# A two-layer decoder on one core: linear attention's sums in column tiles, a new first attention at the start, and another order of the work

## The chip, the core and the metric

The kernel runs on one core of a Trainium2 chip. A core has a matrix engine (TensorE; PE in the profile, its weight loads PEld), VectorE (DVE), ScalarE (ACT), GpSimd (POOL) and SyncE (SP), which here issues all DMAs. The metric is the device time of one execution in microseconds (us).

## The reference

Sixteen sequences `x` of 128 tokens by 256 features pass two decoder layers; every step is `x = layernorm(x + step(x))`. The six steps of one sequence:

```python
x = _layernorm(x + _L0_attn_ref(...))    # causal self-attention, 16 heads of 16
x = _layernorm(x + _L0_xattn_ref(...))   # causal attention to the context, no projections
x = _layernorm(x + _L0_ffn_ref(...))     # 16 experts mixed into one q, k, v; attention; o_proj
x = _layernorm(x + _L1_attn_ref(...))    # causal self-attention, 4 key heads
x = _layernorm(x + _L1_xattn_ref(...))   # linear attention to the context
x = _layernorm(x + _L1_ffn_ref(...))     # gated MLP with LoRA experts, top 2
```

The linear attention, where most of the change lies:

```python
q_prime = jax.nn.relu(jnp.einsum('bhnd,fd->bhnf', q, Wqf))
kv = jnp.einsum('bhnf,bhne->bhfe', k_prime, v)
qkv = jnp.einsum('bhmf,bhfe->bhme', q_prime, kv)
qk_sum = jnp.einsum('bhmf,bhf->bhm', q_prime, jnp.sum(k_prime, axis=2))[..., None]
out = qkv / (qk_sum + 1e-08)
```

## The kernel before

All weights stay on the chip; each sequence passes five stages: A (both attentions of layer 0), M (the mixture of experts), C (keys and values of the linear attention, from the context), B (self-attention and linear attention of layer 1), F (the gated MLP). Several sequences are under way at once. What each engine does, and in which order, is written out by hand in text tables, one per engine: `HEAD_*` for the first sequences, `ORDER_*` for a period that repeats, `TAIL_*` for the end. An entry `B7 nd@4` in `ORDER_PE` is step `nd` of stage B for the sequence whose number is the period's less 7, with PSUM bank 4. The engines agree through semaphores; a step waits for what it reads, and everything behind it on its engine waits with it.

Steps that the text names: on PE `B fq` (features of the queries), `B nd` (numerators and denominators, L817), `B oT` (turns the averaged result, L569), `B pj4` (output projection), `A sc0`/`A sc1` (scores of the two attentions), `A pv0`/`A pv1` (values summed, L604), `M e.0` to `M e.7` (experts, L699), `B xT`, `F rT`, `M wT` (turned inputs). On DVE `mk` and `mx` (mask, maximum), `tp` (the probabilities turned in 32x32 blocks, L1192, in two halves of five), `rr` (sums inverted and spread), `xt` and `ct` (the new sequence's inputs turned), `B o4` (numerators over denominators). On ACT `ex` (exponentials), `fr` (features of the queries, L1015), `B oc4` (copies the turned result). `nd` computes tokens on the partitions, 34 columns for each of 8 pairs of heads: 32 numerators and 2 denominators. A block `pre` ahead of everything loads constants and the first inputs and prepares `simn` (the router's matrix, each column divided by its norm) and `bvT` (a turned bias).

The SP queue's order before the tables begin is this (in `pre` the inputs of sequence 0 were issued):

```python
moe_weights()
context_weights()
for stage, turn, step, part in periods(HEAD_SP, ORDER_SP, TAIL_SP):
```

Of the kernel before, what the change touches and what calls it, by code (L numbers as in the profile page):

```python
# [51 lines left out]
ORDER_PE = """
M6 pT@7 | A5 xT@2 | B7 nd@4 | M6 ao@3 | A5 sc1@5721 | C6 v@3 | B7 oT@4 | M6 o.0@0 | M6 o.1 | B7 pj4@7 | M6 o.2
M6 o.3 | F7 xT@5 | C6 fk@2314 | F7 r@50 | C6 kv@2 | B6 xT@4 | F7 b.0@7 | F7 b.1@1 | F7 b.2@3 | B6 q@7 | B6 v@4
A5 pv1@1 | B6 k@5 | A5 oT@1 | F7 rT@6 | F7 b.3@5 | A4 q@2 | F7 l.0@4 | F7 l.1@6 | F7 l.2@1 | B6 sc@7403 | A4 v@6
M5 xT@1 | F7 b.4@7 | M5 lg@2 | F7 l.3@6 | A4 k@1 | F7 l.4@2 | F7 d.0@40 | F7 d.1 | F7 d.2 | M5 wT@1 | F7 b.5@6
F7 l.5@3 | M5 wb@7152 | F7 d.3 | F7 d.4 | F7 d.5 | A4 sc0@7361 | M5 e.0@4 | M5 e.1 | M5 e.2 | M5 e.3 | B6 rT@6
M5 e.4 | B6 pv@1 | M5 e.5 | A4 rT@7 | B6 pj@2 | M5 e.6 | M5 e.7 | A4 pv0@1 | B6 xT4@3 | M5 qkT@6 | A4 pj@1 | B6 q4@4
M5 s@7 | F7 z | B6 fq@3421 | C5 k@6
"""  # L60
TAIL_PE = """
M13 pT@7 | A14 xT@4 | B12 nd@0 | A14 sc1@1542 | M13 ao@7 | B12 oT@3 | C13 v@0 | B12 pj4@7 | M13 o.0@1 | M13 o.1
M13 o.2 | M13 o.3 | C13 fk@2650 | F12 xT@4 | F12 b.0@7 | F12 b.1@5 | F12 b.2@1 | F12 r@64 | B13 xT@6 | B13 q@6
C13 kv@0 | A14 pv1@6 | B13 v@5 | B13 k@6 | A14 oT@2 | F12 rT@7 | A15 q@3 | F12 b.3@5 | F12 l.0@4 | F12 l.1@6
F12 l.2@1 | B13 sc@7420 | M14 xT@6 | A15 v@3 | A15 k@7 | M14 lg@1 | F12 l.3@6 | F12 l.4@2 | F12 d.0@40 | F12 d.1
F12 b.4@1 | F12 b.5@5 | F12 d.2 | M14 wT@3 | F12 l.5@7 | M14 wb@1623 | F12 d.3 | F12 d.4 | F12 d.5 | A15 sc0@7652
M14 e.0@4 | F12 z | M14 e.1 | M14 e.2 | M14 e.3 | M14 e.4 | B13 rT@6 | B13 pv@5 | M14 e.5 | M14 e.6 | B13 pj@6
M14 e.7 | A15 rT@2 | A15 pv0@5 | M14 qkT@4 | B13 xT4@2 | A15 pj@6 | B13 q4@5 | C14 k@7 | B13 fq@6234 | M14 s@5
A15 xT@1 | B13 nd@3 | M14 pT@1 | A15 sc1@4602 | M14 ao@5 | B13 oT@1 | C14 v@3 | B13 pj4@4 | M14 o.0@1 | M14 o.1
M14 o.2 | M14 o.3 | C14 fk@1620 | F13 xT@7 | F13 b.0@3 | F13 b.1@1 | F13 r@74 | F13 b.2@6 | C14 kv@3 | B14 xT@0  # L70
B14 q@1 | A15 pv1@0 | B14 v@2 | F13 rT@5 | B14 k@3 | A15 oT@7 | F13 l.0@1 | F13 l.1@2 | F13 l.2@6 | B14 sc@5304
F13 l.3@2 | M15 xT@1 | F13 b.3@6 | M15 lg@3 | F13 b.4@5 | F13 d.0@07 | F13 d.1 | F13 l.4@1 | F13 d.2 | M15 wT@2
F13 b.5@3 | F13 l.5@6 | M15 wb@5231 | F13 d.3 | F13 d.4 | F13 d.5 | M15 e.0@3 | M15 e.1 | M15 e.2 | M15 e.3 | M15 e.4
B14 rT@5 | M15 e.5 | B14 pv@1 | M15 e.6 | B14 pj@4 | M15 e.7 | F13 z | B14 xT4@2 | M15 qkT@4 | B14 q4@6 | M15 s@2
C15 k@3 | M15 pT@0 | B14 fq@4257 | M15 ao@6 | C15 v@1 | B14 nd@4 | M15 o.0@7 | B14 oT@6 | M15 o.1 | C15 fk@2540
B14 pj4@6 | M15 o.2 | M15 o.3 | F14 xT@2 | C15 kv@6 | F14 r@50 | B15 xT@7 | B15 q@5 | B15 v@2 | B15 k@7 | F14 rT@4
F14 b.0@1 | F14 b.1@4 | F14 l.0@5 | B15 sc@7203 | F14 b.2@4 | F14 l.1@5 | F14 l.2@1 | F14 l.3@4 | F14 l.4@5
F14 d.0@61 | F14 b.3@3 | F14 l.5@0 | F14 b.4@3 | F14 b.5@2 | F14 d.1 | F14 d.2 | B15 rT@7 | B15 pv@3 | B15 pj@4
F14 d.3 | F14 d.4 | F14 d.5 | B15 xT4@3 | B15 q4@7 | B15 fq@7054 | F14 z | B15 nd@7 | B15 oT@3 | B15 pj4@4 | F15 xT@5
F15 r@67 | F15 b.0@1 | F15 b.1@4 | F15 b.2@2 | F15 b.3@5 | F15 b.4@4 | F15 rT@2 | F15 b.5@6 | F15 l.0@3 | F15 l.1@7  # L80
F15 l.2@0 | F15 l.3@1 | F15 l.4@7 | F15 l.5@3 | F15 d.0@02 | F15 d.1 | F15 d.2 | F15 d.3 | F15 d.4 | F15 d.5 | F15 z
"""
# [1431 lines left out]
```

## Time and profile before

| | |
|---|---|
| three runs | 1336.77, 1337.76, 1339.54 us; median 1337.76 |
| profiled execution | 1335.51 us, of which the span of the profile is 1333.7 us |
| busy, share of the span | PE 1219.1 us (91%), DVE 1001.4 (75%), ACT 713.0 (53%), POOL 457.9 (34%) |
| chain that ended last | PE 86%, DVE 7%, ACT 3%, SP's queue 2%, issue 2% |

The span is not even. From about 236 us to 1065 us it repeats every 75.16 us; ahead of that the pipeline fills, behind it it empties. So a stretch is read by itself: in the repeated part from the time between the same steps of two periods, at the two ends from the chain of waits. In a timeline a row gives start, length, engine, line, operation, and in brackets how long the engine stood idle before it and who released it.

### The profile page before, as it was taken

The page shows a single profiled execution, that of the slowest core. Times are in us where ns is not written, and L with a number is a line of the kernel's source. Part 1 is how long each engine was busy: PE and PEld are TensorE (multiplying, and loading weights), DVE is VectorE, ACT ScalarE, POOL GpSimd, SP SyncE. Part 2 cuts the span into 40 slices and gives each one's busy share as a digit, 9 for nine tenths or more (in the row PEclk, how much of TensorE's full clock was granted, in tenths as well). Part 3 has the DMA queues.
Part 4 walks back from the last instruction along what each step waited for, and adds up shares of the span by engine and source line. Part 5 has one row for each costly group of instructions (what it writes and reads, how often), then busy time and mean ns, then how long its engine had stood idle before and what let it go on. Part 6 is the DMA issues. An engine that isn't in the chain of part 4 may idle for free.

```text
span 1333.7 us, 26088 instructions
## 1 busy us (share of the span) xinstructions
PE 1219.1 (91%) x9434; PEld 942.9 (71%) x9434; DVE 1001.4 (75%) x2231; ACT 713.0 (53%) x2575; POOL 457.9 (34%) x581
## 2 busy tenths in 40 slices
...
DMA packets 60031, 27.87 MB, mean 21 GB/s; under 512 B 45952, under 2 KB 57984, under 8 KB 59904
## 3 DMA queue, kind: packets, MB, share of 16 engines
...
q14 instruction: 50, 0.41, 0.1%
...
## 4 chain that ended last, share of the span: by engine, by line
PE 86%; DVE 7%; ACT 3%; SPq 2%; issue 2%; POOL 0%; DMA 0%; DVEq 0%; ACTq 0%; POOLq 0%
PE ps L699 25%; PE ps L727 8%; PE ps L584 7%; PE ps L856 7%; PE ps L578 7%; PE ps L866 6%; PE ps L594 4%; PE ps L604 4%; DVE probsT L1192 4%; PE ps L876 4%; PE ps L569 3%; PE ps L879 3%; PE ps L817 2%; SPq L471 2%; PE ps L687 1%
## 5 line engine op out<-in xcount | busy, mean ns | idle before, releaser
L699 PE MATMUL ps<-wmoe,m_wx 128*128 128x384 f32 x1024 | 345.4, 491 | 0.1
L699 PEld LDWEIGHTS ps<-wmoe,m_wx 128*128 128x128 f32 x1024 | 192.1, 191 | 127.5 <-issue 7.4
L1192 DVE STREAM_TRANSPOSE probsT<-a_probs 32x512 f32<-32x512 f32 x320 | 224.4, 701 | 8.7 <-ACT a_probs L948 2.7
L1109 POOL TENSOR_TENSOR m_wx<-m_wbc,m_xT 128x512 f32<-128x512 f32 x128 | 161.8, 1269 | 189.1 <-PE ps L699 173.5
L948 ACT ACTIVATE a_probs<-a_probs,a_nmax 128x128 f32<-128x128 f32 x512 | 197.2, 388 | 13.7 <-DVE a_nmax L1180 13.7
L1131 POOL TENSOR_TENSOR f_gu<-f_gu 128x384 f32<-128x384 f32 x96 | 94.0, 998 | 132.4 <-ACT f_gu L1032 132.4
L727 PE MATMUL ps<-wmo,m_wbc 128*128 128x256 f32 x512 | 115.7, 380 | 0.0
L1084 POOL TENSOR_TENSOR a_ve<-a_mv,eps 128x1 f32<-128x1 f32 x32 | 6.1, 189 | 319.0 <-DVE a_mv L1166 319.0
L1192 DVE STREAM_TRANSPOSE probsT<-b_probs 32x512 f32<-32x512 f32 x160 | 112.3, 702 | 2.2
L727 PEld LDWEIGHTS ps<-wmo,m_wbc 128*128 128x128 f32 x512 | 96.0, 190 | 12.7 <-POOL m_wbc L1116 0.2
L856 PE MATMUL ps<-f_xT,wgu 128*128 128x128 f32 (+1 forms) x768 | 100.4, 282 | 4.8 <-ACT f_gu L1027 3.8
L1174 DVE TENSOR_TENSOR a_probs<-ps,mask 128x512 f32<-128x512 f32 x128 | 84.2, 683 | 26.3 <-PE ps L594 26.0
L948 ACT ACTIVATE b_probs<-b_probs,b_nmax 128x128 f32<-128x128 f32 x256 | 99.0, 389 | 0.4
L856 PEld LDWEIGHTS ps<-f_xT,wgu 128*128 128x128 f32 (+1 forms) x768 | 91.9, 188 | 10.1 <-ACT f_gu L1027 4.2
L948 ACT ACTIVATION_READ_ACCUMULATOR a_probs<-a_probs,a_nmax 128x1 f32 x512 | 96.6, 189 | 0.0
L866 PE MATMUL ps<-f_rm,wb 128*128 128x256 f32 (+1 forms) x384 | 94.2, 383 | 0.7 <-DVE f_rm L1368 0.7
L1116 POOL TENSOR_TENSOR m_wbc<-m_wbc,m_aoT 128x512 f32<-128x512 f32 x64 | 79.6, 1273 | 37.8 <-ACT m_aoT L941 37.8
L977 ACT ACTIVATE m_qkv<-ps 128x128 f32<-128x128 f32 x16 | 4.4, 277 | 161.1 <-PE ps L699 161.1
L1180 DVE TENSOR_REDUCE a_nmax<-a_probs 128x4 f32<-128x512 f32 x128 | 83.7, 678 | 1.4
L1376 DVE TENSOR_TENSOR f_gu<-ps,f_gu 128x512 f32<-128x512 f32 x96 | 65.7, 685 | 23.2 <-PE ps L866 17.0
L866 PEld LDWEIGHTS ps<-f_rm,wb 128*128 128x128 f32 (+1 forms) x384 | 65.6, 181 | 10.6 <-DVE f_rm L1368 1.2
L876 PE MATMUL ps<-f_gu,wad 128*128 128x256 f32 x192 | 61.3, 401 | 1.2 <-POOL f_gu L1131 1.2
...
## 6 DMA issues: line engine op xcount, KB each, us to landing
...
```

The lines of the kernel that those rows point to most:

```text
L578: mm = nc.tensor.matmul(b[:, m * P:(m + 1) * P], w[:, c, o + m * P:o + (m + 1) * P], src[:, c, :], start=(c == 0), stop=(c == KC - 1))
L584: mm = nc.tensor.matmul(b[:, 0:n], src[:, c, :], w(c), start=(c == 0), stop=(c == KC - 1))
L699: mm = nc.tensor.matmul(b[:, 0:3 * H0], M.wx[:, n % RING, j * P:(j + 1) * P], wmoe[:, c, G * g + j, :], start=(n == 0 and j == 0), stop=(n ...
L727: mm = nc.tensor.matmul(b[:, 0:D], M.wbc[:, g, j * P:(j + 1) * P], wmo[:, G * g + j, :], start=(g == 0 and j == 0), stop=(g == G - 1 and j ...
L856: mm = nc.tensor.matmul(b[0:w, m * P:(m + 1) * P], wgu[:, c, o:o + w], F.xT[:, c, :], start=(c == 0), stop=(c == KC - 1))
L866: mm = nc.tensor.matmul(b[0:w, m * 2 * P:(m + 1) * 2 * P], wb[:, o:o + w], xam[:, m, :, :], start=True, stop=True)
L876: mm = nc.tensor.matmul(ha[:, 0:2 * P], wad[0:w, f, :], g3(f)[:, 1:3, :], start=(f == 0), stop=(f == FC - 1))
L948: a = nc.scalar.activation(p, p, ACT.Exp, bias=S.nmax[:, 4 * j + n:4 * j + n + 1], accum_out=S.rsum[:, h:h + 1])
L1109: nc.gpsimd.tensor_tensor(M.wx[:, n % RING, :].rearrange("p (j t) -> p j t", j=G), M.wbc[:, g, :].rearrange("p (j t) -> p j t", j=G), M.xT ...
L1131: nc.gpsimd.tensor_tensor(g3(f), g3(f), u3(f), ALU.mult).then_inc(F.h_sb, 1)
L1174: nc.vector.tensor_tensor(S.probs[:, j, :].rearrange("p (h k) -> p h k", h=4), bank(step, j)[:, :].rearrange("p (h k) -> p h k", h=4), mas ...
L1192: v = nc.vector.transpose(probsT[cols, :, :].rearrange("p g (h q) -> p (g h) q", q=P)[:, :, rows], S.probs[rows, :, :].rearrange("p g (h k ...
```

## The change

1. `B nd` is computed turned. The masked sums (`kvb`) and a second tile (`kdb`) in which each head's denominator is repeated over its 16 columns are the stationary operand, 32 columns wide, and the features are streamed: 8 matmuls for the denominators in one bank, 8 for the numerators in another, four side by side in column tiles. `B oT` and `B oc4` go. The old `B o4` is split: `B i4` adds 1e-8 to 256 columns and inverts them, `B o4` multiplies.
2. The turned probabilities of sequence 0 (stage A) and of sequence 15 (stage B) are made by pairs of banks, 10 blocks of 8x32 columns twice, so that the first half needs only half the exponentials.
3. The preparation of `simn` and `bvT` leaves `pre` and is put into steps of stages A and M of sequence 0. The weights of M and of the context are issued behind the loads of sequence 1's turned inputs.
4. All tables are new. The repeated part is 10 periods, not 12, and the last four sequences are written out.

```diff
-FROM, TO = 7, 19
+FROM, TO = 7, 17
 HEAD_SP = """
-A0 lq | A0 lc | A1 lq | A0 lx | A1 lc | A2 lq | A1 lx | A2 lc | A3 lq | A2 lx | C0 lm | C1 lm | A3 lc | C2 lm
+A0 lq | A0 lc | A1 lq | A0 lx | A1 lc | C0 lm | A2 lq | A1 lx | A2 lc | A3 lq | A2 lx | A3 lc | A4 lq | C1 lm | C2 lm
...
                             load(blocks(A.cq, b), quadrants(ctx_in, A.turn)[b, :, :, :, :], A.cq_ld)
+                    if A.turn == 1:
+                        moe_weights()
+                        context_weights()
...
-                moe_weights()
-                context_weights()
                 for stage, turn, step, part in periods(HEAD_SP, ORDER_SP, TAIL_SP):
...
                 def b_num():
                     pe.wait_ge(B.fq_sb, nth(B.fq_sb, G))
                     pe.wait_ge(C.kv_sb, B.turn + 1)
-                    b = opened("B nd", B.o4_sb, 1)
-                    for m in range(NP):
-                        c, g = m // G, m % G
-                        mm = nc.tensor.matmul(b[:, ND * m:ND * (m + 1)], fq[:, g, c * P:(c + 1) * P], C.kvb[:, m, :], start=True, stop=True)
+                    den, num = opened("B nd", B.den_sb, 1, 0), opened("B nd", B.oc_sb, 1, 1)
+                    for b, kv in ((den, C.kdb), (num, C.kvb)):
+                        for c in range(KC):
+                            for g in range(G):
+                                mm = nc.tensor.matmul(b[32 * g:32 * g + 32, c * P:(c + 1) * P], kv[:, G * c + g, :],
+                                                      fq[:, g, c * P:(c + 1) * P], start=True, stop=True,
+                                                      tile_position=(0, 32 * g), skip_group_check=True)
                     mm.then_inc(B.num_ps, 1)
-
-                def b_o4_turned():
-                    pe.wait_ge(B.o4_sb, nth(B.o4_sb, 1))
-                    turned(opened("B oT", B.oc_sb, 1), B.o4, B.o4_ps)
...
                 def probs_turned(S, k, half):
-                    dve.wait_ge(S.prob, nth(S.prob, G * (k + 1)))
+                    alone = (S is A and S.turn == 0) or (S is B and S.turn == SEQS - 1)
+                    dve.wait_ge(S.prob, nth(S.prob, G * k + 2 * half + 2 if alone else G * k + G))
...
-                    for a, b in LOWER[5 * half:5 * half + 5]:
+                    banks = slice(2 * half, 2 * half + 2) if alone else slice(0, G)
+                    for a, b in LOWER if alone else LOWER[5 * half:5 * half + 5]:
...
-                    nc.vector.tensor_tensor(C.kvb[:, :, HW:ND], kv[:, :, HW:VW].broadcast_to([P, NP, 2]), blocks[:, :, 0:HW:HD], ALU.mult).then_inc(C.kv_sb, 1)
+                    nc.vector.tensor_tensor(C.kvb[:, :, :], kv[:, :, 0:HW], blocks, ALU.mult)
+                    nc.vector.tensor_tensor(C.kdb[:, :, :], kv[:, :, HW:VW].broadcast_to([P, NP, HW]), blocks, ALU.mult).then_inc(C.kv_sb, 1)
...
+                def b_inverse_den4():
+                    dve.wait_ge(B.num_ps, nth(B.num_ps, 1))
+                    then(nc.vector.tensor_scalar(B.den, bank("B nd", 0)[:, 0:D], 1e-8, None, ALU.add))
+                    nc.vector.reciprocal(B.den, B.den).then_inc(B.den_sb, 1)
+
                 def b_averaged4():
-                    dve.wait_ge(B.num_ps, nth(B.num_ps, 1))
...
+                    dve.wait_ge(B.den_sb, nth(B.den_sb, 1))
+                    nc.vector.tensor_tensor(flat(B.oT), bank("B nd", 1)[:, 0:D], B.den, ALU.mult).then_inc(B.oc_sb, 1)
```

PE in the repeated part, from the features `B fq` (L808) on; `ps<-c_cxT,xqk` is `C k`, `cst,m_p` is `M pT`, `cst,a_x` is `A xT`, L817 is `B nd`, L719 is `M ao`, L594 is `A sc1`, `cst,b_xT` is `B oT`. Before:

```order
L808 MATMUL ps<-b_qe,xf 128x256 x4
L578 MATMUL ps<-c_cxT,xqk 128x128 x4
L715 MATMUL ps<-cst,m_p 128x128
L569 MATMUL ps<-cst,a_x 128x128 x2
L817 MATMUL ps<-c_kvb,b_probs 128x34 x8
L719 MATMUL ps<-m_pT,m_qkv 128x128
L594 MATMUL ps<-c_cxT,a_qe 128x128 x4
...
L584 MATMUL ps<-xv,c_cxT 128x256 x2
L569 MATMUL ps<-cst,b_xT 128x128 x2
```

The same place now (`fq` is L838, `nd` L848, `C k` L595, `sc1` L611):

```order
L838 MATMUL ps<-b_qe,xf 128x256 x4
L745 MATMUL ps<-cst,m_p 128x128
L586 MATMUL ps<-cst,a_x 128x128 x2
L848 MATMUL ps<-b_probs,c_kdb 32x128 x8
L848 MATMUL ps<-b_probs,c_kvb 32x128 x8
L749 MATMUL ps<-m_pT,m_qkv 128x128
L595 MATMUL ps<-c_cxT,xqk 128x128 x4
L611 MATMUL ps<-c_cxT,a_qe 128x128 x4
```

`C k` stood between `B fq` and `B nd` and now stands behind `M ao`; `B oT` is gone.

DVE at the same place; L1170 is the last norm of F, L1327 to L1329 are the old `B o4`, L1174 and L1180 are `A mk1` and `A mx1`. Before:

```order
L1170 TENSOR_SCALAR f_res<-f_res,f_mv,f_rstd 128x256
L1327 TENSOR_SCALAR b_rsum<-ps 128x16
L1328 RECIPROCAL b_rsum<-b_rsum 128x16
L1329 TENSOR_TENSOR b_xT<-ps,b_rsum 128x256
L1174 TENSOR_TENSOR a_probs<-ps,mask 128x512
L1180 TENSOR_REDUCE a_nmax<-a_probs 128x4
```

Now (L1373 and L1374 are `B i4`, L1378 is `B o4`, L1207 and L1213 are `mk` and `mx`):

```order
L1203 TENSOR_SCALAR f_res<-f_res,f_mv,f_rstd 128x256
L1373 TENSOR_SCALAR b_xT<-ps 128x256
L1374 RECIPROCAL b_xT<-b_xT 128x256
L1207 TENSOR_TENSOR a_probs<-ps,mask 128x512
...
L1378 TENSOR_TENSOR b_qo<-ps,b_xT 128x256
L1213 TENSOR_REDUCE a_nmax<-a_probs 128x4
```

The inverse stands in front of the masks of `A sc1`, the product five operations further on, among them.

SP's queue behind the block `pre`, before (`wmoe`, `wmo` are M's weights, `xqk` the first of the context's, `a_xq` and `a_cq` the turned inputs of sequence 1):

```order
L471 DMA wmoe<-in_moe_qkv 128x1536 x8
L471 DMA wmo<-in_moe_o 128x16x256
L471 DMA xqk<-in_x_qk 128x2x512
...
L471 DMA a_xq<-in_x 32x8x32 x4
L471 DMA a_cq<-in_ctx 32x8x32 x4
```

Now:

```order
L487 DMA a_xq<-in_x 32x8x32 x4
L487 DMA a_cq<-in_ctx 32x8x32 x4
L487 DMA wmoe<-in_moe_qkv 128x1536 x8
L487 DMA wmo<-in_moe_o 128x16x256
L487 DMA xqk<-in_x_qk 128x2x512
```

Sequence 1's turned inputs stood behind the weights and now stand in front of them. On DVE their turning, `A1 xt` and `A1 ct`, stood and stands in front of `A0 tp0`; `A0 rr0` stood in front of `A0 tp0` and now stands behind it. On PE `A1 v` stood in front of `M0 xT` and now stands behind `M0 lg`, the router's product.

## Rows read from the trace of the kernel before

**Rows 1.** One repeated period: length, busy us of each engine, granted PE clock, DMA share, GB/s

```profile
461.80:536.95 75.15, 73.87 (x589) 57.42 (x590) 62.55 (x138) 44.59 (x163) 28.40 (x36) 1.00 0.05 10
```

**Rows 2.** Timeline of PE in one repeated period

```profile
475.08 1.08 PE L604 MATMUL ps<-probsT,b_va 128*32 128x128 f32 x32
476.10 2.85 PE L699 MATMUL ps<-wmoe,m_wx 128*128 128x384 f32 x8
...
489.79 0.71 PE L808 MATMUL ps<-b_qe,xf 32*128 32x256 f32 x8
490.43 1.16 PE L578 MATMUL ps<-c_cxT,xqk 128*128 128x128 f32 x8
...
491.85 1.91 PE L817 MATMUL ps<-c_kvb,b_probs 128*128 128x34 f32 x16
493.59 0.47 PE L719 MATMUL ps<-m_pT,m_qkv 128*128 128x128 f32 x2
...
496.06 0.38 PE L569 MATMUL ps<-cst,b_xT 128*128 128x128 f32 x2
496.28 3.62 PE L727 MATMUL ps<-wmo,m_wbc 128*128 128x256 f32 x16
...
509.44 0.44 PE L569 MATMUL ps<-cst,b_x 128*128 128x128 f32 x2 [1.04 <-DVE b_x L1170]
...
513.78 1.08 PE L604 MATMUL ps<-probsT,a_vc 128*32 128x128 f32 x32
```

**Rows 3.** Timeline of SP, ACT, DVE and POOL in the first 60 us

```profile
7.62 2.91 POOL L464 TENSOR_TENSOR simr<-simr,neg_half 128x16 f32<-128x16 f32 x1 [7.19 <-DVE simr L438]
...
18.08 13.85 SPq L471 DMA_DIRECT2D xqk<-in_x_qk  x1
...
26.72 0.39 ACT L948 ACTIVATE a_probs<-a_probs,a_nmax 128x128 f32<-128x128 f32 x1
...
42.82 0.45 DVE L1210 STREAM_TRANSPOSE a_xT<-a_xq 128x256 f32<-128x256 f32 x1 [18.25 <-DMA a_xq<-in_x]
...
44.45 7.16 DVE L1192 STREAM_TRANSPOSE probsT<-a_probs 32x512 f32<-32x512 f32 x10
...
57.86 0.55 POOL L1085 TENSOR_TENSOR a_rstd<-a_ve,neg_half 128x1 f32<-128x1 f32 x1
```

**Rows 4.** Timeline of PE to the first expert and between B15's scores and values

```profile
44.59 2.07 PE L639 MATMUL ps<-wo,b_probs 128*128 128x256 f32 x4 [25.44 <-DVE a_x L1199]
...
51.75 1.94 PE L604 MATMUL ps<-probsT,a_va 128*32 128x128 f32 x32 [4.66 <-DVE probsT L1192]
...
77.84 1.94 PE L604 MATMUL ps<-probsT,a_vc 128*32 128x128 f32 x32 [15.02 <-DVE probsT L1192]
...
96.08 19.20 PE L699 MATMUL ps<-wmoe,m_wx 128*128 128x384 f32 x56
...
1264.93 0.50 PE L594 MATMUL ps<-b_xT,b_qe 32*128 32x128 f32 x8
...
1284.27 1.08 PE L604 MATMUL ps<-probsT,b_va 128*32 128x128 f32 x32 [0.84 <-ACT f_gu L1027]
```

**Rows 5.** Groups of DVE by line and shape: busy us, mean ns

```profile
L1338 DVE TENSOR_TENSOR f_x<-ps,b_x 128x256 f32<-128x256 f32 x16 | 6.8, 422 | 14.0 <-PE ps L584 14.0
L1216 DVE STREAM_TRANSPOSE c_cxT<-a_cq 128x256 f32<-128x256 f32 x16 | 6.5, 409 | 0.4 <-DMA a_cq<-in_ctx 0.4
L1328 DVE RECIPROCAL b_rsum<-b_rsum 128x16 f32<-128x16 f32 x16 | 4.0, 253 | 0.6
L1279 DVE RECIPROCAL m_one<-m_one 128x1 f32<-128x1 f32 x16 | 2.4, 152 | 0.0
```

**Rows 6.** Timeline of ACT and DVE around `B nd` and `A pv1` of that period

```profile
490.52 1.21 ACT L1015 ACTIVATE b_probs<-ps 128x256 f32<-128x256 f32 x4 [0.29 <-PE ps L808]
...
495.18 0.69 DVE L1174 TENSOR_TENSOR a_probs<-ps,mask 128x512 f32<-128x512 f32 x1 [0.46 <-PE ps L594]
...
509.69 3.58 DVE L1192 STREAM_TRANSPOSE probsT<-a_probs 32x512 f32<-32x512 f32 x5
```

More of the change, by code:

```diff
@@ L51 @@
 """
 ORDER_PE = """
[L53 to L57, printed above, removed]
@@ L58 @@
-M5 e.4 | B6 pv@1 | M5 e.5 | A4 rT@7 | B6 pj@2 | M5 e.6 | M5 e.7 | A4 pv0@1 | B6 xT4@3 | M5 qkT@6 | A4 pj@1 | B6 q4@4
-M5 s@7 | F7 z | B6 fq@3421 | C5 k@6
+A5 xT@7 | B7 nd@10 | M6 ao@5 | C6 k@6 | A5 sc1@2734 | C6 v@5 | M6 o.0@2 | M6 o.1 | B7 pj4@7 | M6 o.2 | C6 fk@7631
+M6 o.3 | F7 xT@7 | C6 kv@4 | F7 r@60 | F7 b.0@2 | B6 xT@7 | F7 b.1@3 | F7 b.2@5 | F7 b.3@1 | B6 q@6 | A5 pv1@3
+B6 v@4 | A5 oT@7 | F7 rT@3 | B6 k@5 | A4 v@4 | A4 q@6 | F7 l.0@0 | F7 l.1@5 | F7 l.2@6 | B6 sc@0273 | M5 xT@4
+F7 b.4@5 | M5 lg@4 | F7 l.3@6 | F7 l.4@7 | A4 k@2 | F7 d.0@40 | F7 d.1 | M5 wT@1 | F7 d.2 | F7 b.5@1 | M5 wb@2563
@@ L64 @@
[L64 to L78, printed above, removed]
@@ new lines @@
+M13 e.3 | M13 e.4 | B12 rT@5 | B12 pv@7 | M13 e.5 | M13 e.6 | B12 pj@6 | M13 e.7 | A14 pv0@7 | M13 qkT@5 | B12 xT4@3
+A14 rT@2 | F11 z | M13 s@5 | B12 q4@6 | A14 pj@4 | M13 pT@0 | B12 fq@1430 | M13 ao@2 | C13 k@7 | A14 xT@4 | B12 nd@65
+A14 sc1@1340 | M13 o.0@2 | M13 o.1 | C13 v@1 | B12 pj4@5 | M13 o.2 | M13 o.3 | F12 xT@4 | C13 fk@6025 | F12 b.0@7
+F12 b.1@3 | F12 b.2@6 | F12 r@14 | B13 xT@6 | C13 kv@0 | B13 q@1 | A14 pv1@5 | B13 v@3 | A14 oT@7 | A15 q@5 | B13 k@6
+F12 rT@7 | F12 b.3@1 | B13 sc@7320 | M14 xT@6 | F12 l.0@5 | F12 l.1@4 | M14 lg@2 | F12 l.2@5 | F12 l.3@7 | F12 l.4@6
@@ new lines @@
+M15 o.1 | B14 pj4@1 | M15 o.2 | M15 o.3 | F14 xT@4 | C15 kv@7 | F14 r@50 | B15 xT@4 | F14 b.0@5 | B15 q@3 | B15 v@6
+B15 k@2 | F14 rT@4 | B15 sc@7162 | F14 b.1@4 | F14 b.2@3 | F14 l.0@1 | F14 l.1@3 | F14 l.2@5 | F14 l.3@6 | F14 b.3@5
+B15 rT@1 | F14 b.4@4 | F14 b.5@2 | F14 d.0@37 | F14 d.1 | F14 l.4@1 | F14 l.5@5 | F14 d.2 | B15 pv@4 | B15 pj@1
+F14 d.3 | F14 d.4 | B15 xT4@0 | B15 q4@4 | B15 fq@1524 | F14 d.5 | B15 nd@05 | F14 z | B15 pj4@3 | F15 xT@5 | F15 r@27
+F15 b.0@3 | F15 b.1@6 | F15 b.2@4 | F15 b.3@6 | F15 rT@3 | F15 b.4@0 | F15 b.5@5 | F15 l.0@4 | F15 l.1@1 | F15 l.2@4
```

301 lines of the change are left out of this document (174 added, 127 removed).

## Prediction

> **What bounds the kernel now.** I read first the windows by stage, then the timeline of PE in one period, then the waits at the two ends. In the repeated part PE is busy 73.87 of 75.15 us at a granted clock of 1.00 (2.4 GHz), DVE 62.55, ACT 44.59 [rows 1]. So there each us less of PE work is worth up to one us of the period, and at most 1.28 us more are to be had from its waits. One of these stands in a row: `B xT` waits 1.04 us for DVE's norm [rows 2].
>
> The start is bound otherwise. ACT ends the exponentials of the first attention at 26.72 + 0.39 = 27.1 us, but DVE turns the probabilities only from 44.45 on. In front of that in its queue stands the turning of sequence 1's inputs, whose load arrives at 42.82, after 18.25 us of idle DVE; SP had issued it behind the weights and stood 13.85 us at `xqk` [rows 3]. PE reaches the first values at 51.75, the second attention's at 77.84 (15.02 idle before it) and the first expert at 96.08 [rows 4].
>
> **The start.** Sequence 1's inputs are now issued in front of the weights, when DVE has turned sequence 0's, so about at 13 to 18 us. The chain anew:
> - Exponentials. Two transposes of the bias now stand in PE's `A0 v`, and DVE does all four masks and two copies before the first maximum. Against one mask before, that is three masks of 0.69 (as L1174 [rows 6]), one or two copies of 0.42 (as L1338 [rows 5]) and 0.6 for PE: 3.3 us later, end 30.4, two banks' end 27.2.
> - Turning by pairs of banks: 20 blocks of 256 columns. A 128x256 block turn takes 0.41 us [rows 5], a 512 column block 0.72 (7.16 for ten [rows 3]). So 0.36 to 0.42 each; I take 0.41: first half 27.2 to 31.3, second to 35.4.
> - The spread sums now come behind the turning (0.5 us: 35.9), and PE waits for them with the bias product and the turned sums: 44.59 to about 47.1 before, hidden under the turning; now 2.5 us in the open, then about 1.0 for the norm of `simn`. Values at 39.4 instead of 51.75: 12.3 gained.
> - Second attention: the first half of the turning lies under the exponentials, which end about 7.2 us before the row at 77.84. Two halves of 4.1, of which the first begins 3.1 us before they end: 5.2 instead of 7.2, 2 gained.
> - `A1 v` moves behind the router's product into the wait for routing: 1.6 gained (its four matmuls of 256 columns are of the kind that takes 2.07 at 44.59 [rows 4], at the low level of 1.2 GHz; between 0 and 2).
>
> Together 15.9: first expert at about 80.2. Waits that are added: POOL inverts `simn`'s norms behind the inverse deviation of `A0 n0`. That took 2.91 us for 16 columns and 0.55 for one [rows 3]. DVE stands for it behind `A0 nm0`, and in its queue wait the masks of `A0 sc1`, for which the scores are due some 4 us later: hidden. Were the 2.91 mostly the first use, it would fall on `A0 n0` and cost up to 2.4. `bvT` is copied 20 us before PE asks. M's weights are issued about 6 us later than before; the first expert reads them at 80. SP then stands at `A1 lc` until POOL's `A0 vc`, behind `A0 n0`, with the late weights queued behind it: some 5 us later, read only well after the first expert. All these I cost at nothing; without that cover they cost what they are late.
>
> **The repeated part, on PE.** `B nd` takes 491.85 to 493.59, 1.74 us. Its new form, 16 matmuls of 32 stationary columns by 128 in column tiles, is exactly that of the values summed: 475.08 to 476.10, 1.02 us. `B oT` takes 496.06 to 496.28 [rows 2]. That is 0.72 + 0.22 = 0.94 us less. Bounds: were the tiles not to overlap, 16 matmuls at the old price are 3.5 us; nothing speaks for it, since the row has the same shape.
>
> Waits. Behind `B kv` two F steps now stand in front of `B xT`, 2.3 us of work, and M's norm is earlier on DVE: of the 1.04 us I leave 0.15; 0.9 less. But `B nd` needs the relus of `B fq`. Before, the last ended at 490.52 + 1.21 = 491.73 and `nd` began at 491.85, 2.06 us behind `fq`'s start at 489.79 [rows 2, 6]; `C k` (0.95 us) lay between. It now lies behind, and only `pT` and `A xT` are left: 0.85 us of idle PE is new, 0 to 0.95. Later `F rT`: DVE's second half of `A tp1` ends at 509.69 + 3.58 = 513.27, `A pv1` begins at 513.78 [rows 2, 6]. Now PE has about 1 us less between `A sc1` and `pv1`, so the 0.5 us of slack there is used up; `F rT`, for which DVE's routing must follow that half, may wait 0 to 0.3. I take 0.15. Sum: -0.94 - 0.9 + 0.85 + 0.15 = -0.84, rounded to -0.8: a period of 74.35 us.
>
> **The inverse over 256 columns.** No row has it. A reciprocal of 1 column takes 152 ns, of 16 columns 253 [rows 5], so 6.7 ns a column: 152 + 255 x 6.7 = 1.9 us. From below a plain operation on 256 columns, 0.42; from above 16 times the row of 16, 4.05. I take 1.9, the line through the two rows, and 2.4 for `B i4` with its addition.
> The Trainium skill (VectorE: DVE Perf Modes, "First, the fixed hardware budget") says that the divide repeats eight times in the pipeline; with that page's clock of 0.96 GHz an estimate of 256 x 8 / 0.96 = 2.1 us, and the sum would be up to 0.2 us a period higher, 3 us in all.
> Where it lies: behind it in DVE's queue stand the masks of `A sc1`, whose scores are ready about 2.6 us after `nd` ends (`ao` 0.4, `C k` 0.95, `sc1` 1.1, and 0.1). So 1.9 is covered, 2.4 in all just so; a longer one delays masks, exponentials, `tp1` and, because DVE runs without a gap up to `pv1`, PE. The product `B o4` comes about 6 us after `nd`, `B pj4` on PE 6.8: covered. DVE's whole work grows by about 2 us to 64.6 of 74.35, ACT loses `oc4`.
>
> **The end.** `B14` and `B15` gain 0.9 each at most; take 1. B15's scores to values took 19.3 us (1264.93 to 1284.27 [rows 4]); turning the first half under the exponentials gives 2. The last chain through `B nd` is as long as before: the reciprocal adds 1.7, turning and copy leave. 3 us together.
>
> **The sum.** The 14 intervals between first experts that hold a `B nd`, -0.8 each: -11.2. With -15.9 and -3: -30.1. The profiled execution took 1335.51 (its span 1333.7), 2.25 below the median of the runs; against its own time 1305.4, against the median of 1337.76: 1307.7. I say 1307.
>
> **Rivals.**
> 1. *The forecast*, its own range 1300 to 1315: 0.53.
> 2. *PE at its own work.* The new order covers the wait of `nd` too. PE's busy 73.87 less 0.94 and 0.2 of waits: 73.1, -2.05 a period, 14 times -28.7, in all -47.6: 1290. For it: DVE and ACT have over 10 us free a period. Against it: `nd` can be no nearer to `fq` than 2 us. 0.23.
> 3. *The gain of the repeated part goes into new waits.* `B xT4`, whose norm DVE now does behind the whole of `A tp0` and no longer between its halves, waits too, 0.3 to 1 us. The period stays 75.2: 1318.9. 0.12.
> 4. *The start hands its wait on*: weights later than their readers, or POOL's power falling on the first norm, 6 us of 15.9 lost: 1313. 0.07.
> 5. *Slower: the inverse is the bound.* At 4.05 us it delays the masks by 2.3 us in each period, and as DVE has no gap up to `pv1` PE loses 2.3 - 0.8 = 1.5: 14 x 1.5 = 21 against 18.9 gained at the ends: 1340. It decides from 3.9 us on; the two rows of reciprocals speak against it. 0.05.
>
> That the change does nothing at the start is not to be expected: the load's place in SP's queue is set by the program.
>
> **Chances.** A difference under 0.2% (2.7 us) is about what a measurement of this kernel can't tell from none. Rivals 1 to 4 are faster: 0.95. The fifth lies on the bound: same 0.02, slower 0.03. The range goes from rival 2 to rival 3, 1290 to 1319, and leaves out its fifth or so.
>
> **What would show it.** Right: the first `tp` ends about 35 us, first expert about 80; `nd` 1.0 us with 0.8 idle in front of it, released by ACT; the reciprocal 1.9; a period of 74.3. Wrong: a period under 73.5 (then `nd` doesn't wait, or PE's work fell more), a reciprocal over 2.5 with DVE releasing `pv1` late, or a first expert after 85, with DMA or POOL as its releaser.

## The result, and the profile after

The changed kernel takes 1324.76 us (median of 4 runs, 1324.25 to 1326.68), the kernel before 1338.59 beside it: ratio 0.9905, interval 0.9893 to 0.9916, so 13.8 us less. The forecast was 1307, its range 1290 to 1319: right in sign, 18 us too low.

The changed kernel's page, part 1, and below it its windows by stage: up to the first expert, the first two intervals between first experts, ten periods, the rest. Columns are window, length, busy time and count of PE, PEld, DVE, ACT and POOL, granted clock, DMA share, GB/s.

```profile
PE 1206.9 (91%) x9658; PEld 913.9 (69%) x9658; DVE 1029.0 (78%) x2261; ACT 733.2 (55%) x2577; POOL 458.2 (35%) x581
```

```profile
0.00:78.88 78.88, 25.43 (x259) 21.15 (x259) 42.93 (x114) 23.14 (x91) 8.71 (x15) 0.73 0.72 216
78.88:146.56 67.68, 56.18 (x399) 40.80 (x395) 39.35 (x85) 25.96 (x108) 19.87 (x24) 0.85 0.04 9
146.56:221.43 74.87, 73.22 (x602) 55.62 (x598) 60.93 (x132) 43.20 (x156) 27.06 (x34) 0.98 0.05 10
221.43:971.17 749.74, 734.92 (x6027) 556.65 (x6023) 636.22 (x1381) 467.39 (x1621) 282.70 (x358) 1.00 0.05 10
971.17:1322.50 351.33, 317.11 (x2389) 239.64 (x2385) 249.56 (x549) 173.52 (x604) 119.91 (x152) 0.97 0.02 6
```

The same windows of a second profile of the unchanged kernel (run `before_again`):

```profile
0.00:95.66 95.66, 28.56 (x260) 22.52 (x260) 39.70 (x94) 23.29 (x91) 8.69 (x15) 0.65 0.59 178
95.66:163.16 67.50, 58.78 (x400) 43.41 (x396) 39.33 (x86) 27.94 (x119) 20.06 (x24) 0.83 0.05 9
163.16:240.17 77.01, 75.53 (x591) 59.44 (x588) 59.77 (x135) 43.87 (x158) 28.09 (x35) 0.97 0.05 10
240.17:991.77 751.60, 738.86 (x5890) 574.34 (x5891) 625.68 (x1380) 447.26 (x1612) 284.72 (x360) 1.00 0.05 10
991.77:1337.60 345.83, 321.40 (x2303) 246.90 (x2303) 236.87 (x537) 172.91 (x600) 117.29 (x148) 0.96 0.02 5
```

Row by row the difference is -16.8, +0.2, -2.1, -1.9 and **+5.5**: the start gave what was forecast, ten periods gave 0.19 each (0.24 in all but two of them), and the end lost. By the same stretches the forecast was -15.9, -8.8 for the twelve intervals (eleven of them at -0.8) and -5.4 for the end. So of the 15.0 us that lie between the forecast 30.1 and these 15.1, the end has 10.9, the repeated part 5.0, and the start is 0.9 better.

One period of the changed kernel on PE, for the rows of [rows 2]:

```profile
550.39 0.71 PE L838 MATMUL ps<-b_qe,xf 32*128 32x256 f32 x8
551.03 0.33 PE L745 MATMUL ps<-cst,m_p 128*128 128x128 f32 x1
551.32 0.44 PE L586 MATMUL ps<-cst,a_x 128*128 128x128 f32 x2
552.38 0.64 PE L848 MATMUL ps<-b_probs,c_kdb 128*32 128x128 f32 x16 [0.63 <-ACT b_probs L1043]
552.84 0.62 PE L848 MATMUL ps<-b_probs,c_kvb 128*32 128x128 f32 x16
553.39 0.49 PE L749 MATMUL ps<-m_pT,m_qkv 128*128 128x128 f32 x2
553.72 1.06 PE L595 MATMUL ps<-c_cxT,xqk 128*128 128x128 f32 x8
554.71 0.50 PE L611 MATMUL ps<-c_cxT,a_qe 32*128 32x128 f32 x8
...
570.25 0.44 PE L586 MATMUL ps<-cst,b_x 128*128 128x128 f32 x2 [0.41 <-DVE b_x L1203]
```

`B nd` is now 552.38 to 553.39, 1.01 us (forecast 1.02), with an idle stretch of 0.63 ahead of it that ACT ends (forecast 0.85); `B xT` still waits 0.41 (forecast 0.15). On DVE, beside it:

```profile
553.60 0.42 DVE L1373 TENSOR_SCALAR b_xT<-ps 128x256 f32<-128x256 f32 x1
554.05 1.75 DVE L1374 RECIPROCAL b_xT<-b_xT 128x256 f32<-128x256 f32 x1
555.90 0.69 DVE L1207 TENSOR_TENSOR a_probs<-ps,mask 128x512 f32<-128x512 f32 x1
```

The inverse takes 1.75 us (forecast 1.9), and the first mask begins 1.19 us behind the first score (555.90 - 554.71), as before (495.18 - 493.99). It is covered. The Trainium skill (VectorE: DVE Perf Modes, "First, the fixed hardware budget") led to an estimate of 2.1; the row is below it.

The start, PE and DVE, for [rows 3, 4]:

```profile
26.27 8.99 DVE L1228 STREAM_TRANSPOSE probsT<-a_probs 32x256 f32<-32x256 f32 x20 [0.79 <-ACT a_probs L976]
```

```profile
35.92 2.08 PE L661 MATMUL ps<-wo,b_probs 128*128 128x256 f32 x4 [16.63 <-DVE a_x L1235]
62.50 1.93 PE L621 MATMUL ps<-probsT,a_vc 128*32 128x128 f32 x32 [14.30 <-issue]
78.88 16.66 PE L729 MATMUL ps<-wmoe,m_wx 128*128 128x384 f32 x48
```

The end, B15 from its turns on:

```profile
1256.96 8.98 DVE L1228 STREAM_TRANSPOSE probsT<-b_probs 32x256 f32<-32x256 f32 x20
1265.97 0.25 DVE L1234 RECIPROCAL b_rsum<-b_rsum 128x16 f32<-128x16 f32 x1
1266.25 0.29 DVE L1235 COPY b_xT<-b_rsum 128x256 f32<-128x256 f32 x1
1266.60 0.69 PE L586 MATMUL ps<-cst,b_xT 128*128 128x128 f32 x2 [8.35 <-DVE b_xT L1235]
1276.25 1.08 PE L621 MATMUL ps<-probsT,b_va 128*32 128x128 f32 x32
```

PE stands 8.35 us for the spread sums, which DVE now makes behind all 20 turned blocks. Queued behind that one transpose on PE are 9 us of `F14` products that need nothing of B15. They run from 1267.08 on, in the open, and the values follow only at 1276.25. They are also slower: the granted clock is 0.50 from 1263 to 1272, and their first 16 matmuls take 3.81 us, where they take 2.07 once the wait is gone (end_sums_first). B15's scores to values take 28.1 us (1248.12 to 1276.25) where [rows 4] have 19.3.

### The profile page after: what moved, and what is told of

It is laid out like the page before. It is cut to its first block and busy times, and to the rows that moved or that the text cites. A ratio compares the mean times of both kernels' runs of the same rounds, so it can differ in the third digit from the quotient of the medians.

```text
span 1322.5 us, 26566 instructions
## 1 busy us (share of the span) xinstructions
PE 1206.9 (91%) x9658; PEld 913.9 (69%) x9658; DVE 1029.0 (78%) x2261; ACT 733.2 (55%) x2577; POOL 458.2 (35%) x581
## 5 line engine op out<-in xcount | busy, mean ns | idle before, releaser
L1228 DVE STREAM_TRANSPOSE probsT<-a_probs 32x512 f32<-32x512 f32 (+1 forms) x340 | 227.8, 670 | 5.5 <-ACT a_probs L976 0.8
L1228 DVE STREAM_TRANSPOSE probsT<-b_probs 32x512 f32<-32x512 f32 (+1 forms) x170 | 114.0, 670 | 11.0 <-ACT b_probs L976 8.6
L757 PE MATMUL ps<-wmo,m_wbc 128*128 128x256 f32 x512 | 118.9, 383 | 0.0
L1207 DVE TENSOR_TENSOR a_probs<-ps,mask 128x512 f32<-128x512 f32 x128 | 82.9, 681 | 32.5 <-PE ps L611 31.7
L1213 DVE TENSOR_REDUCE a_nmax<-a_probs 128x4 f32<-128x512 f32 x128 | 82.9, 678 | 1.3
L1055 ACT ACTIVATE f_gu<-ps 128x256 f32<-128x256 f32 x96 | 36.2, 378 | 48.1 <-PE ps L885 25.8
```

Of the source, the lines that this page charges most:

```text
L757: mm = nc.tensor.matmul(b[:, 0:D], M.wbc[:, g, j * P:(j + 1) * P], wmo[:, G * g + j, :], start=(g == 0 and j == 0), stop=(g == G - 1 and j ...
L1207: nc.vector.tensor_tensor(S.probs[:, j, :].rearrange("p (h k) -> p h k", h=4), bank(step, j)[:, :].rearrange("p (h k) -> p h k", h=4), mas ...
L1213: nc.vector.tensor_reduce(S.nmax[:, 4 * j:4 * j + 4], S.probs[:, j, :].rearrange("p (h k) -> p h k", h=4), AX.X, ALU.max, negate=True).the ...
L1228: v = nc.vector.transpose(probsT[cols, banks, :].rearrange("p g (h q) -> p (g h) q", q=P)[:, :, rows], S.probs[rows, banks, :].rearrange(" ...
```

## The experiments

Times are medians; "period" is the distance of first experts' matmuls in the run's trace. The ratios are to the kernel before, and each trace is a single execution.

### The parts alone, in the order before, and the end mended

**start_only**: new start, everything else as before. (`A1 v` also keeps its old place in front of `M0 xT`.)
```diff
 HEAD_DVE (A0 only)
-A0 xt | A0 va | A0 mk0.0 | A0 mx0.0 | ... | A0 ct | ... | A0 rr0 | A0 tp0.0 | A0 tp0.1
+A0 xt | A0 ct | A0 mk0.0 | ... | A0 mk0.3 | A0 va | ... | A0 tp0.0 | A0 tp0.1 | A0 rr0
```


> The old order of work and the old sums of the linear attention, with the new start alone (loads of the experts' weights later, scores ahead of the values, transposes by pairs of banks in A0, the router's norm and the bias product inside). If the start was worth what its stretch shows in the changed kernel (first expert 96.1 -> 78.9), and nothing behind it takes it back, the time falls by 17 us, to 1321.5 against 1338.6. If the first interval takes some of it back whatever stands in it (67.7 us in the changed kernel, 63.9 before), the fall is 13 us and the first interval measures 67.7 here too. Repeated period 75.16 by either.


Measured: 1323.75, ratio 0.9899 (0.9879 to 0.9919); period 75.16. The start alone gives the whole gain of the change.

**tiles_only**: column tiles alone, in the old order.
```diff
-B7 nd@4 | ... | C6 v@3 | B7 oT@4 | M6 o.0@0        (PE)
+B7 nd@4 | ... | C6 v@3 | M6 o.0@0
-B7 o4 | A5 mk1.0 | A5 mx1.0 | ...                  (DVE)
+B7 i4 | A5 mk1.0 | A5 mx1.0 | ... | B7 o4 | ...
```


> The old start and the old order, with the sums in column tiles (both halves in one PSUM bank), no transpose of the result and no copy of it. By the working of the prediction (TensorE's removed 0.94 us a period is on the path): period 74.2, 15 or 16 times -0.94 and 2 at the end, so -16 us, 1322 against 1338.6. Rival, the waits take it: the wait of B xT for its norm, 1.04 us before, grows to 2 us, since that norm is set by VectorE and not by TensorE; period 75.1, time within 2 us of before. Rival in between: VectorE's inverse of 1.75 us pushes the masks of A's second scores back by 1 us, and half is lost: period 74.7, -7 us.


Measured: 1340.91, ratio 1.0027 (1.0014 to 1.0039). The period is 74.64, but every third one 76.1. The window of such a fall of the clock, and `B xT` in it:

```profile
357.00:360.00 3.00, 2.15 (x17) 2.04 (x17) 2.88 (x7) 0.39 (x2) 0.00 (x0) 0.91 0.23 35
360.00:363.00 3.00, 3.00 (x17) 3.00 (x16) 2.94 (x5) 0.66 (x2) 0.00 (x0) 0.52 0.39 80
```

```profile
359.26 0.53 PE L569 MATMUL ps<-cst,b_x 128*128 128x128 f32 x2 [0.85 <-DVE b_x L1167]
```

The granted clock goes to 0.5 (1.2 GHz) for about 3 us behind the wait of `B xT`, and that period is 1.5 us longer. Two intervals of the end are longer too (81.5 and 80.2 for 75.4 and 75.8): there `C v`, in the bank of the sums, stands 3.7 us for `B o4`, since the inverse of 1.75 us lies ahead of it.

**both_old_order**: start and tiles in the old order.


> New start and column tiles together in the old order of work. If the two parts add up and the rewritten order is what lost them, the time is before minus 17 minus the gain of the tiles alone: 1305 to 1310 with a period of 74.2 to 74.5, and faster than the changed kernel (1324.8) by 15 us. If the rewritten order is at worst neutral, it comes out at 1322 to 1327.


Measured: 1326.61, ratio 0.9927 (0.9904 to 0.9950). The parts add up to the start's gain alone; the period is 74.65 with every third or fourth one 76.0 to 76.4. The changed kernel, which differs from it in the order of the work, is not told apart from it (1324.76). One undisturbed period:

```profile
674.18:748.83 74.65, 73.38 (x604) 56.21 (x604) 64.16 (x139) 44.45 (x162) 28.45 (x36) 1.00 0.05 10
```

**end_sums_first**: the changed kernel, last turn of B.
```diff
-B15 tp.0 | B15 tp.1 | B15 rr
+B15 rr | B15 tp.0 | B15 tp.1
-alone = (S is A and S.turn == 0) or (S is B and S.turn == SEQS - 1)
+alone = S is A and S.turn == 0
```


> The changed kernel with one thing undone at its end: in the last turn of B the spread of the inverse sums stands ahead of the transposes again, and the transposes go over all four banks (7.2 us in place of 9.0). If the 8.35 us for which TensorE stands at the last B's transpose of the sums is what the end lost, the transpose starts at about 1258, TensorE's 9 us of base and down products lie beside VectorE's transposes (to 1265.5), and the span falls by 7 to 9 us: 1316 to 1318 against 1324.8. Rival: the chain through the last B's probabilities sets the end and the wait is cover; then only the shorter transposes count, -1.8, 1323.


Measured: **1315.19**, ratio 0.9835 (0.9819 to 0.9851), 9.6 below the changed kernel. DVE and PE:

```profile
1257.49 0.25 DVE L1234 RECIPROCAL b_rsum<-b_rsum 128x16 f32<-128x16 f32 x1 [0.36 <-ACT b_probs L976]
1257.99 7.16 DVE L1228 STREAM_TRANSPOSE probsT<-b_probs 32x512 f32<-32x512 f32 x10
1258.18 0.39 PE L586 MATMUL ps<-cst,b_xT 128*128 128x128 f32 x2
1265.38 1.08 PE L621 MATMUL ps<-probsT,b_va 128*32 128x128 f32 x32
```

Scores to values are 17.2 us (from 1248.20), and from the thirteenth first expert on the run takes 340.7 us, where `before_again` has 345.8.

### What the order costs, and what the waits do

**order_old_sums**: the changed kernel's order and start, with the old sums, `B oT` and `B oc4` put back.
```diff
-B7 nd@10 | M6 ao@5 | C6 k@6 | A5 sc1@2734 | C6 v@5 | M6 o.0@2
+B7 nd@1 | M6 ao@5 | C6 k@6 | A5 sc1@2734 | C6 v@5 | B7 oT@0 | M6 o.0@2
```


> The changed kernel's start and its order of work, with the old sums of the linear attention (128 columns by 34, the division per head, the transpose and its copy put back where they stood before relative to their neighbours). The changed kernel's period is 74.92. If the column tiles are worth the 0.95 us of TensorE work that they take out and the new order costs what is missing, the period here is 75.6 to 75.9 and the time 1335 to 1340, slower than the start alone in the old order (1323.8). Rival: the tiles are worth nothing, the freed time being waited away, and the period stays 74.9 to 75.1 with the time at 1325 to 1328.


Measured: 1351.45, ratio 1.0098 (1.0081 to 1.0115). Two neighbouring periods:

```profile
301.90:379.43 77.53, 76.16 (x593) 58.42 (x590) 61.88 (x138) 47.30 (x164) 28.45 (x36) 0.98 0.04 10
379.43:455.38 75.95, 74.59 (x594) 57.02 (x590) 61.81 (x138) 47.30 (x164) 28.46 (x36) 1.00 0.05 10
```

At full clock the new order makes the period 75.95 for 75.16 with the same matmuls, and PE's busy time 74.59 for 73.87 [rows 1]. Against that the tiles bring it to 74.92: they are worth 1.03 here, a little over their forecast 0.94. And every second period loses another 1.5 us to the clock, which the changed kernel does not. With start_only, tiles_only and both_old_order the four combinations are these (us; in brackets the mean of ten periods, falls of the clock included; the tiles of the old order have one bank in place of two):

| | old sums | column tiles |
|---|---|---|
| old order | 75.16 (75.16, before_again) | 74.65 (75.09) |
| new order | 75.95 (76.72) | 74.92 (74.97) |

So neither part has a price of its own. The order costs 0.79 with the old sums and 0.27 with the tiles; the tiles give 0.51 in the old order and 1.03 in the new. In the whole time the tiles are worth some 27 us in the new order. In the old one they are worth nothing: most of what they give in the periods goes to the clock, and two intervals at the end, whose tables were made for the old sums, take another 10 us (tiles_only).

On ACT the new order is more work: six table loads (ACT_TABLE_LOAD) of 1.28 us in a period, where the old one has four. They are covered: one_bank_k_ahead below takes two of them out, and its period does not fall.

**k_ahead_of_sums**: on end_sums_first, the key projection ahead of the sums.
```diff
-A5 xT@7 | B7 nd@10 | M6 ao@5 | C6 k@6 | A5 sc1@2734 | C6 v@5
+C6 k@5 | A5 xT@7 | B7 nd@10 | M6 ao@6 | A5 sc1@2734 | C6 v@6
```


> The kernel with the end mended (1315.2), and in the repeated part the context's key projection (1.0 us of TensorE) back ahead of the linear attention's sums, so that the sums no longer come up before their last feature copy. If the wait of 0.63 us that the new order made there is on the path, it goes and the period falls from 74.92 to 74.3: ten periods, -6 us, 1309. Rival: the wait moves to the transpose of B's input, 0.41 -> about 1.0, since that one ends with VectorE; period 74.9 and 1315. If the clock then falls now and then as in the old order, each such period is 1.5 us longer.


Measured: 1316.87, ratio 0.9846 (0.9830 to 0.9863), not told apart from end_sums_first. Period 74.68. The wait of 0.63 is gone, and another stands in a row on PE:

```profile
406.12 3.69 PE L757 MATMUL ps<-wmo,m_wbc 128*128 128x256 f32 x16 [0.43 <-DVE a_probs L1207]
```

`M o.0` takes the first bank of `A sc1`, whose mask is queued behind the inverse.

**no_inverse**: the changed kernel without the reciprocal of 256 columns.
```diff
-then(nc.vector.tensor_scalar(B.den, ..., 1e-8, None, ALU.add))
-nc.vector.reciprocal(B.den, B.den).then_inc(B.den_sb, 1)
+nc.vector.tensor_scalar(B.den, ..., 1e-8, None, ALU.add).then_inc(B.den_sb, 1)
```


> The changed kernel without the reciprocal of the 256 columns (the result is multiplied by the denominator in place of being divided by it): 1.75 us of VectorE less per period. If the inverse is covered, as the prediction has it, the period stays 74.92 and the time within 2 us of 1324.8. Rival: VectorE's row from the sums to the norm of M has no gap, so that 1.75 us less there takes the 0.41 wait of B xT away, and the masks of A's second scores come sooner: period 74.5, -4 to -6 us.


Measured: 1323.88, ratio 0.9891 (0.9875 to 0.9908); period 74.94, the waits 0.62 and 0.42 unchanged. The inverse costs nothing in the repeated part: without it DVE stands idle for 1.87 us ahead of the first mask of `A sc1`. At the end, from the fifteenth first expert on, the run is 1.6 us shorter without it.

**both_old_banks**: both_old_order with other banks in the last turns (`B12 nd@3`, `C14 v@1`, `M14 o.0@3`).


> New start and column tiles in the old order, with two bank numbers changed in the last turns: in the kernel before it C13 v and C14 v opened the bank of the sums and so stood 3.6 us for VectorE's multiplication. If those two waits made the two long intervals of the end (80.2 and 79.7 where before has 75.4 and 75.8), the time falls from 1326.6 to about 1317, period 74.65 with every third at 76.1. If it stays at 1325 or more, the long intervals have another cause.


Measured: 1326.43, ratio 0.9909 (0.9893 to 0.9926). A miss: the two intervals are 79.3 still. The wait has only moved, from `C v` to `B pj4`, which stands 2.8 us for `B o4`. By this the old order of the end has too little PE work between `nd` and `pj4` to cover the inverse.

### The start, and the end, in halves

**loads_only**: the kernel before, with the weights' loads moved behind sequence 1's blocks, and `A0 ct` put second on DVE.
```diff
-moe_weights()
-context_weights()                    (ahead of all SP's steps)
+if A.turn == 1:                      (at the end of A lq)
+    moe_weights()
+    context_weights()
-A0 xt | A0 va | A0 mk0.0 | ... | A0 ct
+A0 xt | A0 ct | A0 va | A0 mk0.0 | ...
```


> The kernel before with the loads of the experts' and the second cross attention's weights issued behind the first sequence's and second sequence's own blocks, and the first context's transpose on VectorE put second; nothing else of the start is changed. If most of the 14 to 17 us of the new start come from the loads (the first input's blocks no longer queued among the weights: VectorE stood 18 us for them), the first transposes of the probabilities begin ten or more us sooner and the time falls by 8 to 10 us, 1328 to 1330. If they come from what was taken out of the preamble (the norm, its power of 2.91 us, the turned bias) and from scores ahead of the values, the time falls by less than 4 us.


Measured: **1320.83**, ratio 0.9871 (0.9855 to 0.9888). Its interval lies below that of the whole change. DVE and PE:

```profile
24.98 0.43 DVE L1211 STREAM_TRANSPOSE a_xT<-a_xq 128x256 f32<-128x256 f32 x1
28.22 7.16 DVE L1193 STREAM_TRANSPOSE probsT<-a_probs 32x512 f32<-32x512 f32 x10
```

```profile
78.59 20.23 PE L700 MATMUL ps<-wmoe,m_wx 128*128 128x384 f32 x56
```

The wait of 18.25 us of [rows 3] is gone, and the first expert comes at 78.6, about where the whole new start of the changed kernel has it (78.9). By the times of the runs the other pieces of the new start come to nothing or less together (1323.75 in start_only).

The place of the first expert alone decides little. The changed kernel and six versions of it have the same start, and their profiles have the first expert at 78.72 (k_ahead_of_sums) to 82.10 (no_inverse): the same early products take the price of one clock or of the other, as `A0 v` at 16.3 to 16.6 us, 1.03 us or 1.91. So pieces of the start are better read between two of its steps that lie at the same clock.

**start_whole_turns**: start_only without the turning by pairs of banks.


> The new start alone in the old order, without the transposes by pairs of banks: the first sequence's probabilities are turned over four banks at a time again. By the prediction the pairs let the first half begin about 3 us sooner and cost 1.8 us (9.0 for 7.2), for each of the two attentions: the first expert comes 1 to 2 us later than with pairs (82.0 -> 83.5), and the time is 1325. Rival: the pairs give nothing, and leaving them out is worth 1.8 us for each attention: first expert 79 to 80.


Measured: 1326.39, ratio 0.9905 (0.9880 to 0.9931). First expert 83.69, where start_only has 81.97 and both_old_banks, with the same start as start_only, 82.77. From the first scores to the bias product it takes 19.06 us for 17.80 (start_only), and from the first attention's values to the second's 26.11 for 25.18 (both_old_banks, at the same clock there): by these two traces the pairs give 1.3 and 0.9 us. The medians do not tell the two apart.

**end_whole_turns**: the changed kernel with B15's turns over all four banks, the sums still behind.


> The changed kernel with half of the mended end: in the last turn of B the transposes go over all four banks (7.2 us in place of 9.0), but the spread of the inverse sums stays behind them. If it is the place of the spread that stops TensorE, its wait shrinks by no more than 1.8 us, from 8.35 to 6.5, and the time is 1323 against 1324.8 and 1315.2. If the transposes by pairs were the cause, the wait is gone and the time is 1316.


Measured: 1327.17, ratio 0.9924 (0.9907 to 0.9940). PE's wait is 6.98 for 8.35, and from the last first expert on the run takes 124.0 us, in the changed kernel 123.7. In end_sums_first, which differs from this version only in the place of `B15 rr`, it takes 113.1. The place of the sums is the cause, not the form of the turns.

**one_bank_k_ahead**: on k_ahead_of_sums, both sums in one bank, `M6 o.0@0`, and `F7 s.5` ahead of `B6 ex.0`.


> A version meant to be the best: the mended end, the key projection ahead of the sums, both halves of the sums in one PSUM bank, so that the experts' output has a bank that is free (in the run with the key projection ahead it stood 0.43 us for the mask of A's second scores), and the last silu of F ahead of B's exponentials, which takes two table loads of 1.28 us out of ScalarE's row. If the waits were on the path the period falls from 74.69 to 74.3, ten periods, -4 us: 1311 to 1313. Rival: the wait goes to the transpose of B's input once more (0.35 -> 0.8), the period stays 74.7, and the time 1315 to 1317.


Measured: 1320.76, ratio 0.9872 (0.9855 to 0.9888). The period stays 74.70 with that wait gone, and two intervals at the end grow (83.9 and 76.8 for 78.8 and 72.5). The tables there were made for two banks; that this is the reason was not tried.

**both_ends_sums_first**: on end_sums_first.
```diff
-A0 tp0.0 | A0 tp0.1 | A0 rr0
+A0 tp0.0 | A0 rr0 | A0 tp0.1
```


> The kernel with the end mended (1315.2), and the same mend at the start: in the first sequence's first attention the spread of the inverse sums stands between the two halves of the transposes, not behind both. Now TensorE's bias product and transpose of the sums run only after all transposes (35.9 to 39.0 us) and the values' sums behind them. If that row is on the path, they lie beside the second half, the values' sums start at 36.0 and not 39.0, the first expert comes at 76 in place of 79, and the time is 1312. Rival: the start is bound further on by the weights' loads or the clock (the loads of the experts' weights, 17.5 to 23 us, end too late), and the time stays at 1315.


Measured: 1315.36, ratio 0.9830 (0.9813 to 0.9846): no gain. PE:

```profile
31.65 2.08 PE L661 MATMUL ps<-wo,b_probs 128*128 128x256 f32 x4 [12.14 <-DVE a_x L1235]
36.09 1.01 PE L670 MATMUL ps<-simsq,m_wbc 128*128 128x16 f32 x4 [1.93 <-issue]
39.59 2.07 PE L601 MATMUL ps<-wo,a_qo 128*128 128x256 f32 x4 [0.63 <-DVE a_qo L1240]
```

The bias product moves from 36.02 to 31.65 and `A pj` from 41.24 to 39.59 (against end_sums_first), but that product now takes 2.07 us and not 1.13, its price at 1.2 GHz. The first expert is at 78.49 for 79.00, and little of what the order gave is left. That the clock took it back fits both traces that have this mend, and is not shown: in no_inverse, where nothing at the start was moved, `A pj` takes 2.07 us as well.

**both_ends_k_ahead**: the same on k_ahead_of_sums.


> The same mend at the start on the version with the key projection ahead of the sums: if its period of 74.69 counts in full, ten periods make 2.4 us, and the time is 1310; the earlier pair (1316.9 and 1315.2) did not show that gain, so the rival is that both versions come out within 2 us of each other.


Measured: **1313.32**, ratio 0.9822 (0.9803 to 0.9842), the fastest version: 11.4 us under the changed kernel. Its period is 74.70. It is not told apart from 1315.

**before_again**: no edit.


> The kernel before, unchanged, for a second profile. Its first interval between experts was 64.0 us, and 66.1 to 67.5 us in every version in the old order. If that difference is a matter of when the clock falls and rises after the start, it comes out anywhere from 64 to 67.5 here, with TensorE's busy time 55 to 58 for the same instructions. If it is the new start that makes it, it is 64.0 again.


Measured: 1337.58, ratio 0.9995 (0.9985 to 1.0006). First interval 67.50, where the other profile of the same kernel has 64.00:

```profile
96.08:160.08 64.00, 55.29 (x400) 40.59 (x396) 39.34 (x86) 27.86 (x119) 20.03 (x24) 0.87 0.05 9
```

PE's busy time for the same 400 matmuls is 58.8 us and 55.3. The difference is the clock: 0.83 and 0.87 over the interval. The Trainium skill (TensorE: Matmul & The Clock Gate, "Part 1: The HAM clock gate") says of the beginning of matmul work that the moment at which the clock rises varies from run to run of one kernel; the two profiles agree, here in the midst of the start.

## Why the prediction was wrong

1. **The start: right in size, partly by luck.** Forecast -15.9 and first expert at 80.2; measured -17.2 (-16.8 against before_again) and 78.88, where profiles of the same start lie between 78.7 and 82.1. The first turns ended at 35.26 (35.4), the first values came at 39.0 (39.4), a block of 256 columns took 0.45 us (0.41). But I had split the gain wrongly. The place of the loads in SP's queue gives all of it (loads_only). The other pieces come to nothing together. The pairs give 1.3 and 0.9 us (start_whole_turns), where I had 2.2 (35.4 for 30.4 + 7.2) and 2, the move of `A1 v` some 1 us, where I had 1.6 (16.4 us from the second values to the first expert, and 17.6 in start_only, which lacks it), and the spread sums behind the turns cost what they bring: in loads_only the turns end at 35.4 too, and the first values come at 35.52, 3.5 us before the changed kernel's.
2. **The repeated part: the step that failed is its sum, in which everything else on PE was put at nothing.** The terms: `nd` -0.73 (forecast -0.72), `oT` -0.22 (-0.22), wait of `B xT` -0.63 (-0.9), wait of `nd` +0.63 (+0.85), `F rT` +0.11 (+0.15). That is -0.84, just the forecast, the two waits being off by as much in opposite ways. The period fell by 0.24 (75.16 to 74.92). I had compared what was removed with what was put in, and taken it as given that all other steps keep their lengths. They do not, and by two ways. In the old order the tiles take out 0.94 and PE's busy time falls by 0.49 only (73.38), as steps behind them grow: `M o.0` and `o.1` take 3.67 us start to start for 3.46, `F xT` 0.49 for 0.31 (tiles_only). And the new order costs 0.27 with the tiles, 0.79 with the old sums, of which PE's busy time shows 0.23 and 0.72. Among its longer steps are `B v` 0.58 us for 0.49, `A oT` 0.54 for 0.33, `F l.0` to `l.2` 2.95 for 2.68, the second half of `M o`, now split by `C fk`, 3.65 for 3.45; others are shorter, as the second half of `B k` 0.45 for 0.66. What makes each of them longer or shorter was not tried and stays open.
3. **The inverse: right.** 1.75 us for 1.9, and covered (no_inverse). Rival 5 has fallen for this order. In the old order it half holds: there the inverse stands ahead of `B o4` at the end, 2.8 to 3.7 us of PE's time (both_old_banks, tiles_only).
4. **The end: the step "turning the first half under the exponentials gives 2" failed**, and it is the largest miss. B15's scores to values took 28.1 us, not 17.3. Its first half did not begin under the exponentials, because three `F14 l` steps stand ahead of it in DVE's queue; it began at 1256.96, when they were all but over. And the spread sums had been moved behind both halves, with `B15 rT` ahead of 9 us of free work in PE's queue. I had noted that place for the start (2.5 us in the open there) and not looked at the end for it. Mended, the end comes out 5.1 us under before_again's; the forecast for that stretch (three intervals of 0.8 and 3) was 5.4. That its scores to values then take 17.2 us, as forecast, is luck: no turn lies under the exponentials there, but these end 9.3 us after the scores begin (1257.49), where before it was 10.4. The mend is 9.6 of the 18 us.
5. **Rival 3 came nearest, with another cause.** Most of the gain of the repeated part did go (1318.9 forecast), not into a wait of `B xT4` (0.14 us in the trace), but into PE's other steps. The rest is the end.
6. **The clock** was in no term. In the old order and in order_old_sums some periods are 1.5 us longer; the changed kernel has no such period after the second interval. Against before_again, that has none in ten periods either, this gave nothing; against the ten periods of tiles_only (three such) and order_old_sums (five) it is some 4 and 8 us. Why the changed kernel is free of it is not shown: it has two shorter waits (0.63 and 0.41) where [rows 2] have one of 1.04, but tiles_only falls behind a wait of 0.85 and order_old_sums has waits of 0.62 and 0.47.
